# Another order of the same steps on five engines of a two-layer transformer kernel

### Which function is being tuned?

```python
xn = _layernorm(x, axis=-1)
x = x + _L0_attn_ref(xn, L0_attn_W_qkv, L0_attn_W_proj) + _L0_ffn_ref(xn, lut, gate_idx, up_idx, down_idx)
xn = _layernorm(x, axis=-1)
x = x + _L1_attn_ref(xn, Wq, Wk, Wv, Wo) + _L1_ffn_ref(xn, gate_w, w1, w2, w3, sw1, sw2, sw3)
```

### What does the change do?

Only the five lists of steps are changed. Each holds the same steps as before. Since numbers that waits count to, and the PSUM pair that a step gets, are worked out from the lists, they follow the new order. The core of the diff (the lists run on where "..." stands):

```diff
     "sp": """
-        LOAD:qkv0 LOAD:wo0 STK:0:0 STK:0:1 STK:0:2 STK:0:3 NM:0 STK:1:0 STK:1:1 STK:1:2 STK:1:3 NM:1 LOAD:qkv1
-        LOAD:wo1 LOAD:gu1_0 LOAD:gu1_1 LOAD:gu1_2 LOAD:gu1_3 LOAD:gu1_4 LOAD:gu1_5 LOAD:gu1_6 LOAD:dn1_0 LOAD:dn1_1
-        STK:2:0 ESEL STK:2:1 LOAD:dn1_2 STK:2:2 LOAD:dn1_3 STK:2:3 LOAD:dn1_4 NM:2 LOAD:dn1_5 STK:3:0 STK:3:1
-        LOAD:dn1_6 STK:3:2 STK:3:3 NM:3 OUT:2 OUT:3
+        LOAD:qkv0 LOAD:wo0 STK:0:0 STK:0:1 STK:0:2 STK:0:3 NM:0 STK:1:0 STK:1:1 STK:1:2 LOAD:qkv1 STK:1:3 LOAD:wo1
+        NM:1 LOAD:gu1_0 LOAD:gu1_1 LOAD:gu1_2 LOAD:gu1_3 LOAD:gu1_4 LOAD:gu1_5 LOAD:gu1_6 LOAD:dn1_0 LOAD:dn1_1
+        LOAD:dn1_2 LOAD:dn1_3 LOAD:dn1_4 LOAD:dn1_5 STK:2:0 ESEL STK:2:1 STK:2:2 STK:2:3 LOAD:dn1_6 NM:2 STK:3:0
+        STK:3:1 STK:3:2 STK:3:3 NM:3 OUT:2 OUT:3
     "pe": """
-        X:0 QK:0 V:0 X:1 MAX:0:0 MAX:0:1 WARM:11 MXM:0:0 WARM:1 MXM:0:1 WARM:3 MAX:0:2 MXM:0:2 MAX:0:3 G:0:0 MXM:0:3
-        MAX:0:4 MXM:0:4 WARM:0 WARM:9 WARM:2 MAX:0:5 WARM:8 MXM:0:5 WARM:12 MAX:0:6 MXM:0:6 WARM:6 MAX:0:7 MXM:0:7
-        G:0:1 NM:0 QK:1 WARM:5 ST:0:0 STM:0:0 WARM:13 WARM:10 ST:0:1 ST:0:2 STM:0:1 WARM:7 STM:0:2 WARM:4 ST:0:3
+        WARM:11 X:0 WARM:7 WARM:5 WARM:3 WARM:10 QK:0 WARM:12 V:0 X:1 MAX:0:0 WARM:13 WARM:8 MXM:0:0 WARM:1 MAX:0:1
+        MXM:0:1 MAX:0:2 MXM:0:2 MAX:0:3 MXM:0:3 G:0:0 MAX:0:4 MXM:0:4 WARM:6 MAX:0:5 WARM:9 MXM:0:5 MAX:0:6 MXM:0:6
+        MAX:0:7 MXM:0:7 WARM:2 WARM:0 NM:0 QK:1 G:0:1 ST:0:0 STM:0:0 ST:0:1 STM:0:1 ST:0:2 WARM:4 STM:0:2 PV:0:0
...
-        STM:0:3 ST:0:4 PV:0:0 STM:0:4 ST:0:5 D:0:0 STM:0:5 PV:0:1 MAX:1:0 MXM:1:0 ST:0:6 STM:0:6 MAX:1:1 MXM:1:1
-        PV:0:2 MAX:1:2 MXM:1:2 ST:0:7 STM:0:7 G:0:2 PV:0:3 MAX:1:3 MXM:1:3 V:1 MAX:1:4 MXM:1:4 MAX:1:5 MXM:1:5
-        MAX:1:6 MXM:1:6 MAX:1:7 MXM:1:7 G:0:3 NM:1 TR:0 G:0:4 D:0:1 ST:1:0 STM:1:0 ST:1:1 STM:1:1 ST:1:2 STM:1:2
+        ST:0:3 STM:0:3 ST:0:4 STM:0:4 ST:0:5 STM:0:5 PV:0:1 MAX:1:0 MAX:1:1 MXM:1:0 PV:0:2 MXM:1:1 ST:0:6 STM:0:6
+        MAX:1:2 MXM:1:2 G:0:2 ST:0:7 MAX:1:3 STM:0:7 MXM:1:3 G:0:3 MAX:1:4 MAX:1:5 MXM:1:4 PV:0:3 MXM:1:5 D:0:0 V:1
+        MAX:1:6 MXM:1:6 MAX:1:7 MXM:1:7 D:0:1 TR:0 NM:1 G:0:4 OT:0 G:0:5 ST:1:0 ST:1:1 STM:1:0 STM:1:1 D:0:2 ST:1:2
...
-        D:1:1 G:1:5 CT:2 D:1:2 G:2:0 D:1:3 D:1:4 D:1:5 G:2:1 G:2:2 MAX:2:0 MAX:2:1 MXM:2:0 G:2:3 MXM:2:1 CB0:2 G:2:4
+        STM:1:7 D:0:3 D:0:4 D:0:5 PV:1:3 TR:1 G:1:1 OT:1 X:2 G:1:2 PROJ:1 QK:2 VR:2 G:1:3 G:1:4 D:1:0 G:1:5 G:2:0
+        D:1:1 D:1:2 D:1:3 CT:2 D:1:4 G:2:1 D:1:5 G:2:2 G:2:3 MAX:2:0 MAX:2:1 MXM:2:0 MXM:2:1 D:2:0 G:2:4 CB0:2
...
     "act": """
...
-        HI:gu1_2 H:1:2 LT:2 G:1:4 H:1:3 ROTHI:2 G:1:5 H:1:4 HI:dn1_1 HI:dn1_0 H:1:5 G:2:0 CT:2 G:2:1 HI:gu1_4 H:2:0
-        G:2:2 ESEL G:2:3 H:2:1 H:2:2 CB0:2 HI:gu1_5 HI:dn1_2 HI:gu1_6 H:2:3 G:2:4 G:2:5 CB1:2 HI:dn1_3 X:3 H:2:4
+        CT:2 HI:dn1_2 HI:dn1_1 G:2:2 H:2:1 H:2:2 G:2:3 HI:dn1_5 HI:gu1_5 ESEL G:2:4 CB0:2 H:2:3 CB1:2 G:2:5 HI:dn1_3
...
     "dve": """
...
-        QK:1 SELECT:2:3 SELECT:2:4 SELECT:2:5 SELECT:2:6 BIT:3:1 BIT:3:2 SELECT:3:0 BIT:3:3 SELECT:3:1 MAX:1:0
-        SELECT:3:2 G:0:1 MAX:1:1 MAX:1:2 SELECT:3:3 SELECT:3:4 BIT:4:0 SELECT:3:5 MAX:1:3 SELECT:3:6 MAX:1:4 MAX:1:5
-        MAX:1:6 MAX:1:7 G:0:2 BIT:4:1 LO:wo0 SELECT:4:0 BIT:4:2 SELECT:4:1 TR:0 SELECT:4:2 G:0:3 SELECT:4:3 BIT:4:3
+        SELECT:2:4 SELECT:2:5 SELECT:2:6 BIT:3:1 BIT:3:2 BIT:3:3 G:0:0 SELECT:3:0 MAX:1:0 MAX:1:1 G:0:1 SELECT:3:1
+        MAX:1:2 SELECT:3:2 BIT:4:0 SELECT:3:3 MAX:1:3 SELECT:3:4 MAX:1:4 SELECT:3:5 MAX:1:5 SELECT:3:6 G:0:2 MAX:1:6
+        MAX:1:7 G:0:3 TR:0 BIT:4:1 LO:wo0 BIT:4:2 SELECT:4:0 OT:0 SELECT:4:1 BIT:4:3 SELECT:4:2 SELECT:4:3 G:0:4
...
```

More of the change, by code:

```diff
@@ L104 @@
-        G:0:1 NM:0 QK:1 WARM:5 ST:0:0 STM:0:0 WARM:13 WARM:10 ST:0:1 ST:0:2 STM:0:1 WARM:7 STM:0:2 WARM:4 ST:0:3
-        STM:0:3 ST:0:4 PV:0:0 STM:0:4 ST:0:5 D:0:0 STM:0:5 PV:0:1 MAX:1:0 MXM:1:0 ST:0:6 STM:0:6 MAX:1:1 MXM:1:1
-        PV:0:2 MAX:1:2 MXM:1:2 ST:0:7 STM:0:7 G:0:2 PV:0:3 MAX:1:3 MXM:1:3 V:1 MAX:1:4 MXM:1:4 MAX:1:5 MXM:1:5
-        MAX:1:6 MXM:1:6 MAX:1:7 MXM:1:7 G:0:3 NM:1 TR:0 G:0:4 D:0:1 ST:1:0 STM:1:0 ST:1:1 STM:1:1 ST:1:2 STM:1:2
-        OT:0 G:0:5 PV:1:0 ST:1:3 ST:1:4 STM:1:3 D:0:2 STM:1:4 ST:1:5 PV:1:1 STM:1:5 PROJ:0 PV:1:2 ST:1:6 ST:1:7
@@ L109 @@
-        STM:1:6 D:0:3 STM:1:7 D:0:4 D:0:5 PV:1:3 TR:1 G:1:0 OT:1 X:2 G:1:1 PROJ:1 QK:2 G:1:2 G:1:3 D:1:0 VR:2 G:1:4
-        D:1:1 G:1:5 CT:2 D:1:2 G:2:0 D:1:3 D:1:4 D:1:5 G:2:1 G:2:2 MAX:2:0 MAX:2:1 MXM:2:0 G:2:3 MXM:2:1 CB0:2 G:2:4
-        MAX:2:2 MAX:2:3 MXM:2:2 MXM:2:3 D:2:0 G:2:5 CB1:2 MAX:2:4 MXM:2:4 D:2:1 MAX:2:5 MXM:2:5 X:3 G:2:6 MAX:2:6
-        MAX:2:7 MXM:2:6 MXM:2:7 D:2:2 D:2:3 QK:3 D:2:4 NM:2 G:2:7 G:2:8 D:2:5 ST:2:0 CB2:2 G:2:9 ST:2:1 ST:2:2
-        G:2:10 D:2:6 D:2:7 ST:2:3 ST:2:4 PV:2:0 G:2:11 D:2:8 ST:2:5 MAX:3:0 MXM:3:0 G:2:12 PV:2:1 ST:2:6 MAX:3:1
@@ new lines @@
+        STM:1:2 PV:1:0 ST:1:3 ST:1:4 STM:1:3 G:1:0 STM:1:4 PV:1:1 ST:1:5 STM:1:5 PROJ:0 PV:1:2 ST:1:6 ST:1:7 STM:1:6
+        STM:1:7 D:0:3 D:0:4 D:0:5 PV:1:3 TR:1 G:1:1 OT:1 X:2 G:1:2 PROJ:1 QK:2 VR:2 G:1:3 G:1:4 D:1:0 G:1:5 G:2:0
+        D:1:1 D:1:2 D:1:3 CT:2 D:1:4 G:2:1 D:1:5 G:2:2 G:2:3 MAX:2:0 MAX:2:1 MXM:2:0 MXM:2:1 D:2:0 G:2:4 CB0:2
+        MAX:2:2 MXM:2:2 D:2:1 MAX:2:3 CB1:2 MXM:2:3 G:2:5 MAX:2:4 MAX:2:5 MXM:2:4 MXM:2:5 G:2:6 X:3 MAX:2:6 MXM:2:6
+        D:2:2 D:2:3 MAX:2:7 MXM:2:7 QK:3 NM:2 D:2:4 D:2:5 G:2:7 G:2:8 ST:2:0 ST:2:1 G:2:9 D:2:6 G:2:10 ST:2:2 PV:2:0
@@ new lines @@
+        ST:2:3 ST:2:4 G:2:11 ST:2:5 ST:2:6 PV:2:1 D:2:7 MAX:3:0 CB2:2 MXM:3:0 G:2:12 ST:2:7 MAX:3:1 MXM:3:1 PV:2:2
+        MAX:3:2 MAX:3:3 MXM:3:2 MXM:3:3 D:2:8 G:2:13 D:2:9 MAX:3:4 MAX:3:5 MXM:3:4 D:2:10 MXM:3:5 PV:2:3 MAX:3:6
+        MAX:3:7 MXM:3:6 MXM:3:7 G:3:0 D:2:11 VR:3 D:2:12 TR:2 NM:3 G:3:1 G:3:2 D:2:13 ST:3:0 ST:3:1 G:3:3 CT:3
+        ST:3:2 PV:3:0 ST:3:3 CB0:3 D:3:0 G:3:4 G:3:5 D:3:1 G:3:6 ST:3:4 ST:3:5 PV:3:1 D:3:2 D:3:3 G:3:7 G:3:8 ST:3:6
+        ST:3:7 PV:3:2 G:3:9 D:3:4 G:3:10 CB1:3 CB2:3 PV:3:3 OT:2 D:3:5 D:3:6 D:3:7 PROJ:2 TR:3 D:3:8 G:3:11 G:3:12
@@ L119 @@
+        D:3:9 OT:3 G:3:13 D:3:10 PROJ:3 D:3:11 D:3:12 D:3:13
     """,
     "act": """
[L121 to L128, removed]
-        HI:gu1_2 H:1:2 LT:2 G:1:4 H:1:3 ROTHI:2 G:1:5 H:1:4 HI:dn1_1 HI:dn1_0 H:1:5 G:2:0 CT:2 G:2:1 HI:gu1_4 H:2:0
@@ L135 @@
-        ST:3:5 H:3:7 G:3:8 ST:3:6 ST:3:7 PV:3:2 H:3:8 G:3:9 G:3:10 PV:3:3 H:3:9 G:3:11 CB2:3 H:3:10 OT:3 G:3:12
-        H:3:11 G:3:13 H:3:12 H:3:13
+        CAST:0 VALUE:0:0 VALUE:0:1 HI:qkv0 VALUE:0:2 X:0 VALUE:0:3 VALUE:0:4 VALUE:0:5 VALUE:0:6 QK:0 VALUE:0:7 V:0
+        CAST:1 VALUE:1:0 VALUE:1:1 VALUE:1:2 VALUE:1:3 VALUE:1:4 X:1 CAST:2 VALUE:1:5 WHI:0 HI:wo0 VALUE:1:6
+        VALUE:1:7 VALUE:2:0 VALUE:2:1 VALUE:2:2 VALUE:2:3 WHI:1 VALUE:2:4 VALUE:2:5 VALUE:2:6 NM:0 VALUE:2:7 CAST:3
+        QK:1 VALUE:3:0 ST:0:0 ST:0:1 VALUE:3:1 ST:0:2 G:0:0 G:0:1 ST:0:3 PV:0:0 ST:0:4 ST:0:5 WHI:2 PV:0:1 VALUE:3:2
@@ new lines @@
+        VALUE:3:3 VALUE:3:4 ST:0:6 VALUE:3:5 PV:0:2 CAST:4 VALUE:3:6 ST:0:7 VALUE:3:7 H:0:0 VALUE:4:0 G:0:2
+        VALUE:4:1 H:0:1 VALUE:4:2 PV:0:3 V:1 WHI:3 H:0:2 VALUE:4:3 G:0:3 VALUE:4:4 NM:1 VALUE:4:5 G:0:4 OT:0
+        VALUE:4:6 VALUE:4:7 ST:1:0 ST:1:1 H:0:3 ST:1:2 H:0:4 G:0:5 PV:1:0 ST:1:3 ST:1:4 G:1:0 PV:1:1 WHI:4 ST:1:5
+        H:0:5 PV:1:2 HI:qkv1 ST:1:6 ST:1:7 PV:1:3 G:1:1 H:1:0 OT:1 HI:gu1_0 X:2 HI:gu1_1 G:1:2 HI:gu1_2 H:1:1 H:1:2
+        G:1:3 VR:2 G:1:4 HI:gu1_4 HI:gu1_6 H:1:3 LT:2 ROTHI:2 H:1:4 G:1:5 HI:dn1_0 HI:gu1_3 H:1:5 G:2:0 G:2:1 H:2:0
@@ new lines @@
+        CT:2 HI:dn1_2 HI:dn1_1 G:2:2 H:2:1 H:2:2 G:2:3 HI:dn1_5 HI:gu1_5 ESEL G:2:4 CB0:2 H:2:3 CB1:2 G:2:5 HI:dn1_3
+        H:2:4 X:3 HI:dn1_6 G:2:6 HI:wo1 H:2:5 NM:2 H:2:6 G:2:7 HI:dn1_4 ST:2:0 G:2:8 ROTHI:3 ST:2:1 G:2:9 H:2:7
+        G:2:10 ST:2:2 ST:2:3 ST:2:4 PV:2:0 H:2:8 ST:2:5 ST:2:6 CB2:2 H:2:9 H:2:10 PV:2:1 ST:2:7 G:2:11 G:2:12 H:2:11
+        G:2:13 PV:2:2 H:2:12 PV:2:3 G:3:0 H:2:13 VR:3 H:3:0 NM:3 LT:3 G:3:1 G:3:2 ST:3:0 ST:3:1 CT:3 ST:3:2 G:3:3
+        H:3:1 H:3:2 ST:3:3 CB0:3 PV:3:0 G:3:4 H:3:3 G:3:5 H:3:4 ST:3:4 ST:3:5 G:3:6 PV:3:1 H:3:5 G:3:7 H:3:6 G:3:8
@@ L137 @@
+        PV:3:2 ST:3:6 ST:3:7 CB1:3 G:3:9 CB2:3 G:3:10 H:3:7 OT:2 H:3:8 PV:3:3 H:3:9 H:3:10 G:3:11 G:3:12 H:3:11 OT:3
+        H:3:12 G:3:13 H:3:13
     """,
     "dve": """
-        LNS:0 DIFF BIT:0:0 LNN:0 BIT:0:1 BIT:0:2 X:0 BIT:0:3 LO:qkv0 SELECT:0:0 CONST LNS:1 SELECT:0:1 SELECT:0:2
-        SELECT:0:3 LNN:1 QK:0 SELECT:0:4 BIT:1:0 SELECT:0:5 SELECT:0:6 BIT:1:1 X:1 SELECT:1:0 BIT:1:2 SELECT:1:1
-        BIT:1:3 SELECT:1:2 MAX:0:0 MAX:0:1 MAX:0:2 SELECT:1:3 BIT:2:0 SELECT:1:4 MAX:0:3 SELECT:1:5 MAX:0:4
@@ L142 @@
-        SELECT:1:6 MAX:0:5 BIT:2:1 MAX:0:6 MAX:0:7 G:0:0 BIT:2:2 SELECT:2:0 BIT:2:3 SELECT:2:1 BIT:3:0 SELECT:2:2
-        QK:1 SELECT:2:3 SELECT:2:4 SELECT:2:5 SELECT:2:6 BIT:3:1 BIT:3:2 SELECT:3:0 BIT:3:3 SELECT:3:1 MAX:1:0
-        SELECT:3:2 G:0:1 MAX:1:1 MAX:1:2 SELECT:3:3 SELECT:3:4 BIT:4:0 SELECT:3:5 MAX:1:3 SELECT:3:6 MAX:1:4 MAX:1:5
```

(24 more changed lines are left out.)

### What did one profiled run look like?

How to read it: one execution, slowest core, us unless ns; L and a number is a source line. 1 busy time by engine, 2 the same in 40 slices (tenths; PEclk the granted TensorE clock), 3 DMA queues, 4 the chain that set the end, 5 groups by cost and what they waited for, 6 DMA issues and landing times.

```text
span 231.5 us, 4679 instructions; the slowest of 8 cores (224.4 to 231.5 us)
## 1 busy us (share of the span) xinstructions
PE 199.5 (86%) x1742; PEld 171.0 (74%) x1742; DVE 162.2 (70%) x325; ACT 139.9 (60%) x236; POOL 92.6 (40%) x96
## 2 busy tenths in 40 slices
PE   0139189999869999989989699999999999999994
PEld 0138077886456677789979688998887879988893
DVE  1389988999995998576886637886664883523662
ACT  2498994999954878735573645057661336555430
POOL 5103040330300404419658694948753106366230
PEclk9999959999967999999999769999999999999999
DMA  5891465103543041499106861012663000100001
GB/s 121 256 310 45 65 104 91 16 7 51 98 66 60 3 145 40 151 227 295 61 10 125 162 136 46 0 51 34 103 123 62 3 3 0 48 3 0 0 3 45
DMA packets 9957, 18.34 MB, mean 79 GB/s; under 512 B 2384, under 2 KB 3728, under 8 KB 9936
## 3 DMA queue, kind: packets, MB, share of 16 engines
q1 hardware_dynamic: 9936, 18.05, 34.0%
HBM read 11.16 MB, written 0.52 MB: 50 GB/s over the span
## 4 chain that ended last, share of the span: by engine, by line
PE 56%; DVE 20%; SPq 7%; DMA 6%; issue 5%; ACT 4%; DVEq 0%; ACTq 0%
DVE values L822 10%; PE gu L508 7%; SPq L451 6%; PE gu L509 6%; PE gu L510 6%; PE acc L508 4%; PE acc L509 3%; PE acc L510 3%; PE pv L625 3%; DMA idx<-idx 3%; DVE mx L930 3%; DMA stk<-split 2%; PE paira L571 2%; PE pairb L571 2%; PE pairb L580 2%
## 5 line engine op out<-in xcount | busy, mean ns | idle before, releaser
L718 ACT ACTIVATE values<-bits,lut,lutd 128x1024 f32<-128x1024 uint16 (+2 forms) x40 | 42.1, 1096 | 3.8 <-DVE bits L814 3.8
L822 DVE COPY_PREDICATED values<-bits,values 128x1024 f32<-128x1024 uint16 (+2 forms) x35 | 42.1, 1203 | 0.9
L508 PE MATMUL gu<-xT,wG 128*128 128x256 f32 x112 | 33.9, 302 | 0.2 <-DVE hb L971 0.2
L509 PE MATMUL gu<-xT,wG 128*128 128x256 f32 x112 | 32.1, 286 | 0.0
L510 PE MATMUL gu<-xT,wG 128*128 128x256 f32 x112 | 32.0, 286 | 0.0
L1004 POOL TENSOR_TENSOR hs<-hb,hs 128x256 fp32r<-128x256 f32 (+1 forms) x18 | 15.4, 859 | 31.9 <-ACT hs L798 31.9
L798 ACT CAST hs<-hb 128x256 fp32r<-128x256 f32 (+1 forms) x40 | 16.1, 407 | 15.7 <-POOL hb L1032 10.5
L1032 POOL TENSOR_TENSOR hb<-hb,combB 128x256 f32<-128x256 f32 x22 | 17.0, 777 | 19.7 <-DVE hb L971 19.7
L789 ACT ACTIVATE th<-gu 128x256 f32<-128x256 f32 (+1 forms) x40 | 15.3, 382 | 15.4 <-PE gu L510 15.4
L963 DVE SCALAR_TENSOR_TENSOR th<-th,gu 128x256 f32<-128x256 f32 (+1 forms) x40 | 16.5, 413 | 10.4 <-ACT th L789 10.3
L508 PEld LDWEIGHTS gu<-xT,wG 128*128 128x128 f32 x112 | 21.6, 193 | 2.4 <-issue 0.8
(11 more groups left out here) (182 smaller groups left out, 568.3 us busy)
## 6 DMA issues: line engine op xcount, KB each, us to landing
stk<-split SPq DMA_DIRECT2D x96, 64.0 KB, 2.4
rawG<-w_lin SPq DMA_DIRECT2D x7, 512.0 KB, 9.6
rawA<-w_lin SPq DMA_DIRECT2D x8, 256.0 KB, 4.0
idx<-idx SPq DMA_DIRECT2D x2, 512.0 KB, 8.5
rawQ<-w_lin SPq DMA_DIRECT2D x1, 776.0 KB, 5.8
rawB<-w_lin SPq DMA_DIRECT2D x1, 768.0 KB, 9.2
idx<-idx SPq DMA_DIRECT2D x2, 384.0 KB, 10.2
xt<-x_in SPq DMA_DIRECT2D x2, 256.0 KB, 6.2
```

The source lines that it names most:

```text
L508: pe.matmul(out, lhs(0), rhs(0), start=start, stop=False, **more)
L509: pe.matmul(out, lhs(0), rhs(1), start=False, stop=False, **more)
L718: act.activation(value_of(r, j), bit_of(r, 0), ACT.Identity, scale=lutd[:, j:j + 1], bias=lut[:, 2 * j:2 * j + 1]).then_inc(value_done, 1)
L822: dve.copy_predicated(value_of(r, kept), bit_of(r, bit), value_of(r, other)).then_inc(select_done, 1)
```

### How fast was the old version?

| what | us |
|---|---|
| median of 3 runs (230.91 to 231.91) | 231.73 |
| time of the profiled execution | 233.23 |
| its span on the slowest core (core 2) | 231.5 |
| spans of the 8 cores | 224.4 to 231.5 |
| TensorE busy | 199.5 |
| VectorE busy | 162.2 |
| ScalarE busy | 139.9 |
| GpSimd busy | 92.6 |

### What did the forecast say?

The prediction took TensorE to bound the kernel, busy 199.5 of 231.5 us. It counted 2.1 us at the broadcast of the routing weights and 0.3 us at the first stretch: 231.7 - 2.4 = 229.3 us, range 225.0 to 233.5 us.

### Did it help?

The kernel now needs 3.5% less time.

The new order takes 224.38 us (median of 4 executions, 222.96 to 239.04) against 231.82 us (230.91 to 233.05). In the execution at 239.04 us the cores of one die ran at a mean granted clock of 0.81 to 0.82; it is left out of the ratio, as slow executions are of every ratio here. Without it the median is 223.63 us, 8.2 us less than before; the ratio is 0.965 with a 95% interval of 0.959 to 0.971. The profiled execution took 225.13 us, its slowest core (core 5) a span of 223.4 us, the 8 cores 216.2 to 223.4 us. The gain is on every core: the median span of the cores is 217.9 us, and 227.4 us in the executions of before that ran beside the first experiments.

What follows compares the result with a forecast made beforehand.

Steps and rivals of the forecast that it cites:

- the other 0.3 us: At the stretch from 60 us, TensorE gets gate tiles earlier to fill the wait for row maxima: 0.3 us counted.
- TensorE bounds the kernel, and only its waits, its clock and the end can move: Whole kernel: TensorE is busy 199.5 of 231.5 us; no operation goes away, so waits, lower-clock stretches and end can move.
- ceiling of 9.3 us for two stalls: Stretches from 60 and 126 us: waits of 2.0 and 1.8 us plus clock, 3.0 and 2.5 us, at most.
- Nothing at the stall from 60 to 72 us: TensorE's wait for batch 1's row maxima and the half clock behind it: the prediction counted only 0.3 us won there.
- one gate step more (0.8 us): VectorE, ahead of batch 1's last maximum: same selections as before and one gate step more, about 0.8 us.
- No term for the start: Start of the kernel: nothing counted, since VectorE and the loads rule there.
- Half of a stall's 4.3 us, 2.1 us, at the broadcast of the routing weights: Stretch from 126 us: one more down product, some 0.75 us, and later gate tiles ahead of the broadcast; 2.1 us won.
- The way to the other side: Later ESEL and extra gate step lengthen both stalls about 1 us each, half clock 3 us longer: 235.2 us; slower, chance 0.25.

Runs made afterwards that it cites:

- the first experiments: The experiments told first: zero products alone moved in the old order, ratio 1.003; put back in the new order, 225.55 us; one selection earlier in the old order, 231.08 us.

### Why was the prediction right in direction and under a third of the size?

It said 229.3 us, 2.4 us faster, with a range down to 225.0 us; measured are 224.38 us over all four executions and 223.63 us without the one at 239.04 us, 7.4 to 8.2 us faster. Its terms are 2.1 us and 0, which give 229.6 us; no term names the other 0.3 us.

**Main cause of the outcome.** TensorE loses less time in layer 0, before layer 1's input is transposed: it gets there at 96.6 instead of 101.5 us on the median core, with one gate tile of 1.5 us more behind it. By stretches it loses 2.5 us less up to 60 us, 3.3 us less from 60 to 80 us and 0.3 us less from 80 to 100 us. With layer 0's steps alone in the new order, and layer 1's steps in the old (but for one step, moved so that the mixture makes no wait of its own), the kernel took 225.55 us, a ratio of 0.980 (0.972 to 0.989), where the whole change has 0.965 (0.959 to 0.971). The layer 1 steps alone took nothing off (1.000, 0.996 to 1.005), in a mixture that had a wait of 2.2 us of its own; so layer 1's share, 2.6 us by the traces, is not shown by a run.

**TensorE bounds the kernel, and only its waits, its clock and the end can move: nearly right.** Idle time and time at half clock fell by 8.4 us on the median core of the profiles, and the last matmul ended 9.0 us sooner. It left out one thing: a change between the three-part products and score products costs about 0.1 us on either side, and the new list has 39 unbroken runs of them instead of 45; 6 x 0.2 us is an estimate of 1.2 us, all in layer 1. The profiles point the same way: the time that TensorE did not lose is 188.3 to 189.3 us in the three with layer 1 in the new order, and 189.9 to 191.5 us in the seven with it in the old. The prediction's ceiling of 9.3 us for two stalls held by luck: those two stretches gave 3.3 us (60 to 80 us) and 2.2 us (120 to 140 us), and the rest came from elsewhere.

**Nothing at the stall from 60 to 72 us: the step that failed.** The prediction counted VectorE's work up to the last maximum of batch 1, found one gate step more (0.8 us), and left the stall as it was. (The new list has one selection more there as well, six instead of five.) But TensorE's 2.0 us were a wait for the second maximum. Ahead of that one the old list had a selection and a gate step, and the selection took 2.98 to 3.07 us on all cores, because a GpSimd subtraction had begun 0.1 to 0.2 us earlier; its fellows take 0.97 us. In the new order the first two reductions stand together, and the selection that meets the subtraction begins first. TensorE's wait there went from 2.0 to 0.3 us, the stretch from 60 to 80 us lost 1.5 instead of 4.8 us, and the clock fell there on 2 of 8 cores instead of 6. The collision alone is only a part: with that one selection moved in the old order the kernel took 231.08 us, a ratio of 0.9965 (0.9921 to 1.0009), since waits of 0.64 and 1.96 us turned into one of 1.77 us. The rest of the 3.3 us comes with the layer 0 lists as a whole; which step has which share was not settled.

**No term for the start: failed too.** The prediction looked only behind the first 30 us, where TensorE waits little. Up to 60 us TensorE lost 2.5 us less. The zero products, which stood among the maxima and scores, now stand mostly in the wait for the first weights. Putting them back took the new kernel from 223.63 to 225.55 us (0.976 against 0.965), some 2 us. It is no gain on its own: moved alone in the old order they changed nothing (1.003, 0.995 to 1.011), where TensorE lost 4.0 us less up to 40 us and 5.9 us more from 40 to 60 us.

**Half of a stall's 4.3 us, 2.1 us, at the broadcast of the routing weights: right in kind and about in size.** One more down product ahead of it covered 0.6 us (1.8 to 1.2 us on the slowest cores), and the half clock behind the wait, below 1.00 on 5 of 8 cores before, is left on one. ScalarE copies four more weight pieces ahead of the table's cast, not two as the prediction read; the cast still had to wait for its load (0.4 us on core 0), so this cost nothing. From 100 to 140 us TensorE loses 3.0 us less, 0.8 of it at an earlier wait for the routing weights, which the prediction had not counted. That half would be won was a round figure, so the fit of its size is in part luck.

**The way to the other side** (longer stalls, 235.2 us) did not come: both stalls got shorter.

Three single steps moved in the old order (that selection, the routing transpose one down product later, the broadcast one gate tile later) gave 229.66 us, a ratio of 0.984 (0.976 to 0.993): under half of the gain. The gain is the sum of many small places, not one.

### What carries over to other kernels?

Look for instructions in a group that take two or three times as long as their fellows, and at what the neighbour engine began just before: a group's mean (1203 ns here) hides one of 3 us, and a change of order can free it. Size a stall by the work ahead of the very result that the engine waits for, here the second maximum and not the last. Price an order of steps by the lost time per stretch over all cores, idle time and half clock together, and not by one wait on the slowest core, since the metric takes the slowest of eight, and the clock behind a stall falls on some cores and not on others (here on 6 and on 5 of 8). When one wait is taken away, ask what the same engine waits for next: here two waits of together 2.6 us became one of 1.8 us.

### What did the runs show of the hardware?

The order in which two engines began decided, by 0.1 us, which of them took longer. A VectorE selection of 0.98 us that began 0.11 us behind a GpSimd subtraction took 3.07 us; where it began 0.10 us ahead, it kept its 0.98 us and the subtraction took 3.07 instead of 2.37 us. On TensorE, matmuls of 256 columns of the three-part products follow each other in 0.12 us, across different weights and outputs too, but 0.22 to 0.23 us where the list changes to score products or back.
